# The time-mixing stage laid out by feature on 128 partitions, with a new order of work on all engines

### What is the reference?

```python
xx = jnp.pad(x, ((0, 0), (1, 0), (0, 0)))[:, :-1]
xk = x * time_mix_k + xx * (1.0 - time_mix_k)     # likewise xv, xr
k = jnp.exp(jnp.clip(xk @ Wk, -60.0, 30.0))
v = xv @ Wv
r = xr @ Wr
sum_k = jnp.cumsum(k, axis=1)
kv = k * v
W = jnp.where(d >= 0, time_w[jnp.clip(maxlen - 1 - d, 0, maxlen - 1)], 0.0)
wkv = jnp.einsum('tu,buc->btc', W, kv)
rwkv = jax.nn.sigmoid(r) * wkv / sum_k
return rwkv @ Wo
```

### What does the change do?

The sums over time now take the data as the stationary operand and the matrix as the moving one, so that they come out with 2 x 64 features on partitions and 2 x 93 tokens along them. The receptances are computed in the same layout by products of their own. Denominators, reciprocals and quotients are then 128 x 186, and the quotients go to the output product as they are; `turn_quotients` and the copy to `rt` are gone. PSUM banks are dealt out anew, with two each for keys and values, receptances and sums. The order of work is new on every engine; among others the clip stands ahead of the reciprocal, the sums of group i + 2 are made at step i in place of those of i + 1, and the scaling of the norm is one step later and near the start of VectorE's step.

```diff
--- before.py
+++ after.py
@@ -1403,23 +1403,23 @@
         xt = k.sb("t_xt", [128, 2, GB, TE], F16)
         raw = k.sb("t_exp_raw", [T, 2, GB, D])
         ek = k.sb("t_exp_k", [T, 2, GB, D])
-        er = k.sb("t_exp_r", [T, 2, GB, D])
         v = k.sb("t_v", [T, 2, GB, D])
         kv = k.sb("t_kv", [T, 2, GB, D])
-        den = k.sb("t_den", [T, GB, D])
-        inv = k.sb("t_inv", [T, GB, D])
-        rw = k.sb("t_rw", [T, 2, GB, D])
-        rt = k.sb("t_rwt", [128, 2, 2 * T])
-        KVR, SUM, XB, RT, OUT = 0, 2, 4, 5, 6
+        er = k.sb("t_exp_r", [128, 2, 2 * T])
+        den = k.sb("t_den", [128, 2 * T])
+        inv = k.sb("t_inv", [128, 2 * T])
+        rw = k.sb("t_rw", [128, 2, 2 * T])
+        KV, R, SUM, XB, OUT = 0, 2, 4, 6, 7
         bank = k.bank
-        (s_set, s_xt, s_kvr, s_raw, s_clip, s_er, s_v, s_kv, s_sum, s_den, s_inv, s_rw, s_rtr, s_rt, s_out) = (
-            k.sem("t_" + x) for x in ("zeroed", "x_columns", "kvr", "exps_raw", "exps_clipped", "exp_r", "v_copied", "kv", "sums",
-                                      "denominators", "inverses", "rw", "rw_turned", "rw_copied", "outputs"))
+        (s_set, s_xt, s_kvm, s_rm, s_raw, s_clip, s_er, s_v, s_kv, s_sum, s_den, s_inv, s_rw, s_out) = (
+            k.sem("t_" + x) for x in ("zeroed", "x_columns", "keys_values", "receptances", "exps_raw", "exps_clipped", "exp_r",
+                                      "v_copied", "kv", "sums", "denominators", "inverses", "rw", "outputs"))
         block = ctx.enter_context(nc.Block())
-
-        def kvr(q, which):
-
-            return bank[KVR + q][0:T, 0:6 * D].rearrange("p (b n e) -> p b n e", b=2, n=3)[:, :, which, :]
+        terms = [(1, k.hi["kvra"]), (1, k.lo["kvra"]), (0, k.hi["kvrb"]), (0, k.lo["kvrb"])]
+        def keys_values(p, which):
+            return bank[KV + p][0:T, :].rearrange("p (b n e) -> p b n e", b=GB, n=2)[:, :, which, :]
 
         @block.tensor
         def _(pe):
@@ -1429,61 +1429,54 @@
                 pe.wait_ge(s_kv, g + 1)
 
                 wait(pe, s_rw, g - 1)
-                nc.tensor.matmul(bank[SUM + p][0:T, 0:GB * D], k.time[:, :], kv[:, p, :, :].rearrange("p b e -> p (b e)"),
-                                 start=True, stop=True)
-                nc.tensor.matmul(bank[SUM + p][0:T, GB * D:2 * GB * D], k.c("tri")[0:T, :],
-                                 ek[:, p, :, :].rearrange("p b e -> p (b e)"), start=True, stop=True).then_inc(s_sum, 1)
+                for m, (x, w) in enumerate(((kv, k.time[:, :]), (ek, k.c("tri")[0:T, :]))):
+                    for s in range(2):
+                        last = nc.tensor.matmul(bank[SUM + p][:, (2 * m + s) * T:(2 * m + s + 1) * T],
+                                                x[:, p, 2 * s:2 * s + 2, :].rearrange("p b e -> p (b e)"), w,
+                                                start=True, stop=True)
+                last.then_inc(s_sum, 1)
 
             def multiply(g, p):
                 if not exists(g):
                     return
                 pe.wait_ge(s_xt, g + 1)
+                wait(pe, s_raw, g - 1)
+                wait(pe, s_v, g - 1)
                 for b in range(GB):
-                    if b % 2 == 0:
-
-                        wait(pe, s_raw, 2 * g - 2 + b // 2 + 1)
-                        wait(pe, s_er, 2 * g - 2 + b // 2 + 1)
-                        wait(pe, s_v, 2 * g - 2 + b // 2 + 1)
-                    terms = [(1, k.hi["kvra"]), (1, k.lo["kvra"]), (0, k.hi["kvrb"]), (0, k.lo["kvrb"])]
                     for m, (at, w) in enumerate(terms):
-                        last = nc.tensor.matmul(bank[KVR + b // 2][0:T, b % 2 * 3 * D:(b % 2 + 1) * 3 * D],
-                                                xt[:, p, b, at:at + T], w[:, :], start=m == 0, stop=m == 3)
-                    if b % 2 == 1:
-                        last.then_inc(s_kvr, 1)
-
-            def turn_quotients(g, p):
+                        last = nc.tensor.matmul(bank[KV + p][0:T, b * 128:(b + 1) * 128], xt[:, p, b, at:at + T],
+                                                w[:, 0:2 * D], start=m == 0, stop=m == 3)
+                last.then_inc(s_kvm, 1)
+                wait(pe, s_er, g - 1)
+                batches = xt[:, p, :, :].rearrange("p (s h) t -> p h s t", h=2)
+                for m, (at, w) in enumerate(terms):
+                    for h in range(2):
+                        last = nc.tensor.matmul(bank[R + p][h * D:(h + 1) * D, 0:2 * T], w[:, 2 * D:3 * D],
+                                                batches[:, h, :, at:at + T], start=m == 0, stop=m == 3)
+                last.then_inc(s_rm, 1)
+            def output(g, p):
                 if not exists(g):
                     return
                 pe.wait_ge(s_rw, g + 1)
-
-                wait(pe, s_rt, g)
-                for s in range(2):
-                    last = nc.tensor.transpose(bank[RT][:, s * T:(s + 1) * T],
-                                               rw[:, p, 2 * s:2 * s + 2, :].rearrange("p b e -> p (b e)"),
-                                               k.c("ident")[0:T, 0:T])
-                last.then_inc(s_rtr, 1)
-
-            def output(g, p):
-                if not exists(g):
-                    return
-                pe.wait_ge(s_rt, g + 1)
 
                 wait(pe, n.added, g)
                 for s in range(2):
-                    last = nc.tensor.matmul(bank[OUT][0:T, s * 128:(s + 1) * 128], rt[:, p, s * T:(s + 1) * T],
+                    last = nc.tensor.matmul(bank[OUT][0:T, s * 128:(s + 1) * 128], rw[:, p, s * T:(s + 1) * T],
                                             k.c("wo"), start=True, stop=True)
                 last.then_inc(s_out, 1)
 
             def steps(i, p):
                 q = 1 - p
+                output(i, p)
                 multiply(i + 2, p)
-                sums(i + 1, q)
-                turn_quotients(i, p)
-                output(i, p)
                 if exists(i + 3):
 
                     wait(pe, s_xt, i + 3)
                     n.turn(pe, i + 3, q, k.half(XB))
+                sums(i + 2, p)
 
             pipeline(pe, steps, -4, 2, NG - 6)
 
@@ -1491,29 +1484,25 @@
         def _(act):
             def steps(i, p):
                 q = 1 - p
-                if exists(i):
-                    act.wait_ge(s_rtr, i + 1)
-
-                    wait(act, s_out, i - 1)
-                    nc.scalar.activation(rt[:, p, :], bank[RT][:, 0:2 * T], ACT.Copy).then_inc(s_rt, 1)
+                n.high_by_scalar(act, i + 3, q)
                 g = i + 2
                 if exists(g):
+                    act.wait_ge(s_kvm, g + 1)
+                    wait(act, s_clip, g - 1)
+                    nc.scalar.activation(raw[:, p, :, :], keys_values(p, 0), ACT.Exp, scale=1.0 / WS1).then_inc(s_raw, 1)
+                    wait(act, s_kv, g - 1)
+                    nc.scalar.activation(v[:, p, :, :], keys_values(p, 1), ACT.Copy, scale=1.0 / WS1).then_inc(s_v, 1)
+                    act.wait_ge(s_rm, g + 1)
 
                     wait(act, s_den, g - 1)
-                    wait(act, s_kv, g - 1)
-
-                    wait(act, s_clip, g - 1)
-                    for b in range(2):
-                        act.wait_ge(s_kvr, 2 * g + b + 1)
-                        nc.scalar.activation(raw[:, p, 2 * b:2 * b + 2, :], kvr(b, 0), ACT.Exp, scale=1.0 / WS1).then_inc(s_raw, 1)
-                        nc.scalar.activation(er[:, p, 2 * b:2 * b + 2, :], kvr(b, 2), ACT.Exp, scale=-1.0 / WS1).then_inc(s_er, 1)
-                        nc.scalar.activation(v[:, p, 2 * b:2 * b + 2, :], kvr(b, 1), ACT.Copy, scale=1.0 / WS1).then_inc(s_v, 1)
+                    nc.scalar.activation(er[:, p, :], bank[R + p][:, 0:2 * T], ACT.Exp, scale=-1.0 / WS1).then_inc(s_er, 1)
                 if exists(i + 3):
                     act.wait_ge(n.tr, i + 4)
 
-                    wait(act, s_kvr, 2 * (i + 2))
+                    wait(act, s_rm, i + 2)
                     nc.scalar.activation(xt[:, q, :, 1:TE], k.turned(XB), ACT.Copy).then_inc(s_xt, 1)
-                n.high_by_scalar(act, i + 4, p)
 
             act.wait_ge(s_set, 1)
             pipeline(act, steps, -4, 2, NG - 6)
@@ -1521,15 +1510,15 @@
         @block.gpsimd
         def _(pool):
             def steps(i, p):
-                n.root(pool, i + 4, p)
+                n.low(pool, i + 3, 1 - p)
                 if exists(i + 2):
                     g = i + 2
                     pool.wait_ge(s_clip, g + 1)
-                    pool.wait_ge(s_v, 2 * g + 2)
+                    pool.wait_ge(s_v, g + 1)
 
                     wait(pool, s_sum, g - 1)
                     nc.gpsimd.tensor_tensor(kv[:, p, :, :], ek[:, p, :, :], v[:, p, :, :], ALU.mult).then_inc(s_kv, 1)
-                n.low(pool, i + 4, p)
+                n.root(pool, i + 4, p)
 
             nc.gpsimd.memset(xt[:, :, :, :].rearrange("p a b c -> p (a b c)"), 0.0).then_inc(s_set, 1)
             pool.wait_ge(s_set, 1)
@@ -1537,49 +1526,63 @@
 
         @block.vector
```

(61 more changed lines are left out.)

### What does the profiler show before the change?

The page is one execution under the profiler, slowest core; times in us unless marked ns, Lnnn a source line. Parts: engine busy times, 40 slices in busy tenths (PEclk is TensorE's granted clock), DMA queues, the critical chain, the costliest instruction groups (busy, mean ns, idle before and its releaser), DMA issues. The chain is left out here.

```text
span 1124.7 us, 40313 instructions
## 1 busy us (share of the span) xinstructions
PE 991.2 (88%) x12548; PEld 743.7 (66%) x12548; DVE 945.9 (84%) x3458; ACT 755.6 (67%) x2003; POOL 481.3 (43%) x949
## 2 busy tenths in 40 slices
PE   3699888888849999999999999987777789999997
PEld 1366656656638888788878788866666556666664
DVE  1888999998958888888888888869999968888885
ACT  1678888888837767676767677654444357777774
POOL 1666666766612222222222222225555534554452
PEclk9899999999969999999999999999999979999999
DMA  5700000000000000000000000000000000000000
GB/s 199 247 9 4 2 0 0 0 0 0 2 1 3 3 3 1 1 1 1 1 1 0 1 1 2 3 1 1 0 0 0 1 6 16 14 17 14 14 18 19
DMA packets 6759, 17.01 MB, mean 15 GB/s; under 512 B 2630, under 2 KB 5606, under 8 KB 5862
## 3 DMA queue, kind: packets, MB, share of 16 engines
q1 hardware_dynamic: 6080, 15.69, 4.2%
q10 hardware_dynamic: 576, 0.13, 0.1%
HBM read 12.25 MB, written 3.05 MB: 14 GB/s over the span
## 5 line engine op out<-in xcount | busy, mean ns | idle before, releaser
L1307 ACT ACTIVATE e_hidden<-bank,consts 128x372 f32<-128x372 f32 x512 | 256.4, 572 | 69.7 <-PE bank L1217 68.5
L1358 DVE TENSOR_TENSOR e_weighed<-e_hidden,bank 128x372 f32<-128x372 f32 x512 | 271.5, 532 | 37.2 <-ACT e_hidden L1307 23.9
L1242 PE MATMUL bank<-e_weighed,consts 128*64 128x186 f32 x2048 | 185.0, 321 | 1.5 <-DVE e_weighed L1358 1.4
L1217 PE MATMUL bank<-e_xt,w_hi 128*64 128x372 f16 x1024 | 165.4, 323 | 0.0
L1217 PE MATMUL bank<-e_xt,w_lo 128*64 128x372 f16 x1024 | 165.2, 322 | 0.0
L313 POOL TENSOR_TENSOR norm_parts<-normed,norm_parts 93x256 f16<-93x256 f32 x128 | 86.7, 678 | 170.4 <-DVE norm_parts L295 168.5
L1242 PEld LDWEIGHTS bank<-e_weighed,consts 128*64 128x64 f32 x2048 | 148.9, 137 | 15.4 <-DVE e_weighed L1358 4.1
L262 POOL TENSOR_TENSOR rstd<-var_eps,neghalf 93x4 f32<-93x4 f32 x128 | 129.0, 1008 | 10.0
L258 POOL TENSOR_TENSOR var_eps<-variances,eps 93x4 f32<-93x4 f32 x128 | 28.2, 220 | 207.0 <-DVE variances L246 199.4
L220 DVE BATCH_NORM_STATS2 stats<-residual 93x6 f32 (+1 forms) x512 | 86.5, 209 | 19.6 <-DMA residual<-tokens 19.2
L862 POOL TENSOR_TENSOR a_kmask<-a_k,consts 128x752 f32<-128x752 f32 x64 | 91.5, 1449 | 3.6 <-ACT a_k L761 3.0
(11 more groups left out here) (227 smaller groups left out, 2613.3 us busy)
## 6 DMA issues: line engine op xcount, KB each, us to landing
pixels<-in_x SPq DMA_DIRECT2D x4, 1536.0 KB, 8.7
out<-residual SPq DMA_DIRECT2D x32, 93.0 KB
residual<-in_txt SPq DMA_DIRECT2D x2, 1232.0 KB
consts<-in_f SPq DMA_DIRECT2D x1, 2446.5 KB, 23.2
consts<-in_f SPq DMA_DIRECT2D x1, 500.5 KB, 4.0
residual<-tokens SPq DMA_DIRECT2D x12, 32.0 KB, 2.1
consts<-in_f SPq DMA_DIRECT2D x1, 376.0 KB, 15.0
residual<-tokens ACTq DMA_DIRECT2D x4, 32.0 KB, 3.3
```

The costliest lines, as they stand in the source:

```text
L1217: last = nc.tensor.matmul(bank[HB + c % 4][s * D:(s + 1) * D, 0:N], w[:, c * 128 + s * D:c * 128 + (s + 1) * D], xt[:, r, 0:N], start=m == ...
L1242: last = nc.tensor.matmul(bank[YB][s * D:(s + 1) * D, 0:N // 2], w2[:, c, :], wh[:, c % RING, s * (N // 2):(s + 1) * (N // 2)], start=c == ...
L1307: nc.scalar.activation(hid[:, c % RING, :], bank[HB + c % 4][:, 0:N], ACT.Gelu, bias=b1[:, c:c + 1], scale=1.0 / WS0).then_inc(s_g, 1)
L1358: nc.vector.tensor_tensor(wh[:, c % RING, :], hid[:, c % RING, :], bank[WB + c // 2 % 2][:, 0:N], ALU.mult).then_inc(s_z, 1)
```

### How long did it take before?

| what | value |
|---|---|
| median of 3 runs | 1128.85 us (1126.08 to 1130.57) |
| the profiled execution | 1126.45 us |
| its span in the trace | 1124.7 us |
| PE busy over the span | 991.2 us (88%) |
| DVE busy over the span | 945.9 us (84%) |
| ACT busy over the span | 755.6 us (67%) |
| POOL busy over the span | 481.3 us (43%) |

### Did it help?

The edit cost 0.61% of the run time.

The changed kernel takes 1134.76 us (median of 10 runs, 1129.28 to 1141.22) against 1127.97 us before (10 runs, 1126.08 to 1130.57): ratio 1.0061, 95% interval 1.0039 to 1.0084. The profiled execution took 1134.56 us, its span is 1132.8 us.

The account below looks back on a forecast made before the run. VectorE bound the layer before (29.54 of 30 us busy); afterwards a VectorE-GpSimd ring of 4.2 us, taken as 4.25, would save 0.36 us times 32, 11 to 12 us: 1117 us, 1108 to 1125 in 8 of 10 cases.

Parts of the forecast that it names:

- VectorE bounds the layer before: Third layer before the change: VectorE busy 29.54 of 30 us, TensorE 22.03 at full clock, groups 4.61 us apart.
- What the layout saves on VectorE: Three VectorE operations on 128 x 186: reciprocal 0.48 us less, denominator and quotient likelier 0.07 each, about 0.6 a step.
- a ring between VectorE and GpSimd: Clip, product, root, scale, addition, denominator and combinations of the statistics, closed by the new order: 4.2 us with hand-overs.
- the root's 1.28 us: GpSimd's root, now made after the product of keys and values: 829.55 - 828.27 = 1.28 us.
- clip to end of product: From the start of VectorE's clip to the end of GpSimd's product of keys and values: 1.21 us.
- scale to addition: On VectorE after the root: scale, addition and denominator about 0.33 us each when overlapped, estimated from 0.42 us.
- from the sums of the statistics to the third of their combinations: Stretch before the next clip, taken at 827.71 - 827.07 = 0.64 us.
- the 4.25 forecast: Step of the third layer after the change: 4.2 us plus a little for the loop's turns, taken as 4.25 us.
- the 1117 forecast: Whole kernel: 0.36 us less a step, times 32, 11 to 12 us saved; likeliest 1117 us.
- TensorE's full clock: Third layer: TensorE counted at full clock, busy 22.03 of 30 us before the change.
- The way to slower that was named: TensorE's new ring within one step takes 4.8 instead of about 4.2 us: 1135 us; slower by over 0.5% given 0.08.

### Why was the prediction wrong?

The main cause of the slowdown is a collision between VectorE and GpSimd that the new order made. GpSimd's low part of the norm (the second of the two float16 parts into which a normed group is split, 0.67 us) now runs while VectorE combines the statistics or centres; those operations have two operands in SBUF and stand still for it, 0.4 us in a step at full clock, shown as 0.56 in place of 0.16 us or 0.86 in place of 0.42. With GpSimd's reads cut to 0.25 us, its chain kept as long, and the rest as changed, the kernel took 1115.5 us in place of 1134.8. A second loss hangs on the first: TensorE waits for the product of keys and values, 1.21 us in a typical step at full clock, its granted clock is 0.78 to 0.93 of full in the stretches of the layer, and single steps last 5 to 6 us. Filling that gap with unread products brought the clock to 1.00 and the time to 1125.0 us. From the first reciprocal to the last the layer took 142.8 us before and 148.7 after, 139.7 with the gap filled, and 129.0 with the gap filled and the low part cut to 8 of 64 features. So the low clock costs 148.7 - 139.7 = 9.0 us and the collision at full clock 139.7 - 129.0 = 10.7 us, and in this layer a gain of some 13 us became a loss of 6. With the low part cut and nothing added on TensorE the layer took 129.9 us, at clock 1.00 from 780 to 870 us: without the collision the second loss doesn't arise.

Point by point:

- That VectorE bounds the layer before, at 4.61 us a step: right.
- What the layout saves on VectorE, about 0.6 us a step: right in size. The reciprocal lost 0.444 us (0.48 forecast), denominator and quotient 0.078 and 0.060 (0.07 each). With the new layout and the old order of work alone the kernel took 1117.3 us, 12 us less than before; the mean step fell from 4.61 to 4.21 us, so some 0.4 of the 0.6 us reached the time.
- That a ring between VectorE and GpSimd would set the step: right for the steps at full clock, and the root's 1.28 us came out as forecast. In one step at full clock clip to end of product came out shorter, 1.08 us for 1.21 forecast, and scale to addition longer, 0.47 for 0.33.
- The step that failed: the stretch "from the sums of the statistics to the third of their combinations" was taken over at its length of before, 0.64 us. In a step at full clock it took 843.75 - 842.73 = 1.02 us from the start of the combination to the next clip. Its duration before had been measured when GpSimd's low part was over but for its last 0.08 us; the forecast followed who waits for whom and not which instructions of the two engines would overlap. So the ring took 4.47 us at full clock in place of 4.2. Without the collision it took 4.19 us on average, near the 4.25 forecast, and the kernel 1116.0 us, 1 us from the 1117 forecast.
- The forecast also took TensorE's full clock for granted. With the gap filled and the clock at 1.00 the mean step was 139.7 / 31 = 4.51 us; it is the low clock that makes it 4.80, and turns the layer from 3.1 us shorter than before to 5.9 us longer.
- The way to slower that was named, a ring on TensorE (output, keys and values, exponential, clip, product, sums) of 4.8 us a step and 1135 us in all, meets the measured 4.80 and 1134.8 us, but that is luck: 4.80 is a mean of steps of about 4.5 us, which the ring over GpSimd set, and of steps of 5 to 6 us at low clock. For the latter it has the right wait (ScalarE waited 1.26 us there for keys and values). What would make that ring so long was not seen, and slower got a chance of 0.08.

The Trainium skill, "TensorE: Matmul & The Clock Gate", section "A second HAM failure mode: psum-queue depth-cycling", tells of a kernel in which short idle times between groups of products make the clock go back and forth between its two levels. The trace agrees in part: with idle pieces of 0.41 to 1.29 us the clock of the changed kernel swings between 1.2 and 2.4 GHz, and with the gap filled, pieces of at most 0.50 us, it does not; but the kernel before (pieces of 0.41 to 0.77 us) and the one with the short low part (0.88 to 1.10 us) have short idle times in each step too and stay at 1.00, so short idle times alone don't explain it.

### What carries over to other kernels?

When an order of work is changed, check which GpSimd instructions come to lie under VectorE instructions with two SBUF operands, not only who waits for whom; the stall is booked as busy time, so look for one operation whose mean duration grew (here 93 x 8 elements from 186 to 385 ns) and not for idle time. Then look at the granted clock of the stretch: a changed pattern of TensorE's waits can cost about as much again as the stall behind it (9.0 and 10.7 us here). Where layout and order change at once, run the new layout in the old order: it showed a gain of 12 us that the order had hidden.

### What did the runs show of the hardware that was not expected?

- TensorE's idle time in a step was about as long before as after, 0.76 + 0.49 us in two pieces against 1.21 us in one. Before, the clock was 1.00 from 780 to 870 us; after, it was 0.84 to 0.93. With 0.88 to 1.10 us in one piece and shorter steps it was 1.00. Nor does the sum of the waits decide. TensorE's waits from 785 to 875 us (us in total, times, longest us) in the kernel before, the changed kernel and the changed kernel with the short low part, in this order:

```profile
PE bank L1449 <- ACT t_xt L1515: 14.4, 19, 0.8
PE bank L1473 <- ACT t_rwt L1498: 9.1, 20, 0.5
...
PE bank L1434 <- POOL t_kv L1520: 18.9, 19, 1.3
PE bank L321 <- POOL norm_parts L313: 1.4, 3, 0.5
...
PE bank L1435 <- POOL t_kv L1521: 20.0, 21, 1.1
```

  They add up to 23.5, 20.3 and 20.0 us, and only the second kernel had a low clock. Whether the length of the longest piece or something that goes with it decides was not tried.
- With the new layout in the old order it was GpSimd's product of keys and values that became longer, 969 ns on average in place of 720. It starts there just behind VectorE's scaling (822.61 and 822.70 us in one step), which reads two operands from SBUF and kept its 0.42 us; that the same collision held GpSimd up this time was not tried by itself. The step stayed at 4.21 us all the same.
- A memset on GpSimd (0.46 us) under VectorE's centring left that at 0.43 us, against 0.86 us under the low part.
